# Weights of the gate and slot stages in DRAM rows of 16 KB, and x from tile 8 on in loads of four tiles

## The diff under test

Four things change together. `whh` and `wmid` lie in DRAM as one contiguous row of 16 KB for each partition and load (before two rows of 8 KB). Tiles 8 to 31 of x lie and are loaded by fours: one load of 2 MB, 16 KB a partition, with one semaphore, in place of two loads of 1 MB with a semaphore each. Tiles 0 to 7 are loaded as before, out of rows twice as long. `w1a`, `w1b` and the spilled tiles keep rows of 8 KB.

```diff
@@ -47,7 +47,7 @@
     def din(name, shp, dt=F32):
         return nc.dram_tensor(name, shp, dt, kind="ExternalInput").ap()
 
-    x_d = din("x", [NP, P, 2 * D])
+    x_d = din("x", [NT // 4, P, 4 * D])
     out_d = nc.dram_tensor("out", [NT * P, D], F32, kind="ExternalOutput").ap()
     w1a_d = din("w1a", [2, P, 2 * D])
     w1b_d = din("w1b", [2, P, 2 * D])
@@ -57,8 +57,8 @@
     tau_d = din("tau", [1])
     st_d = din("slotT", [P, 8 * NS])
     spk_d = din("slotP", [P, H])
-    whh_d = din("whh", [3, 2, 2, P, 2 * D])
-    wmid_d = din("wmid", [NG, 2, P, 2 * D])
+    whh_d = din("whh", [3, 2, P, GC * D])
+    wmid_d = din("wmid", [NG, P, GC * D])
     x2_d = nc.dram_tensor("x2", [NSP, P, 2 * D], F32, kind="Internal").ap()
     rows_d = din("rows", [NROW, H])
     bqk_d = din("bqk", [P, 4])
@@ -196,7 +196,7 @@
         xTv = xT[:].rearrange("p (u c t k) -> p u c t k", u=2, t=2, k=P)
 
 
-        s_xin = {a: sem(f"xin{a}") for a in (0, 1, *range(2, NT, 2))}
+        s_xin = {a: sem(f"xin{a}") for a in (0, 1, 2, 4, 6, *range(8, NT, 4))}
         s_wm = [sem(f"wm{g}") for g in range(NG)]
         s_whh = [[sem(f"whh{g}{u}") for u in range(2)] for g in range(3)]
         s_spill = [sem(f"spill{p}") for p in range(NSP)]
@@ -243,7 +243,7 @@
             return (2 if j % 2 else 0) if j < NPAIRED else (4 if j % 4 == 3 else 0)
 
         def xin(j):
-            return s_xin[j if j < 2 else j - j % 2]
+            return s_xin[max(a for a in s_xin if a <= j)]
 
         FIRST, LAST = -4, NP + 6
         SPILL_AT = {4: 0, 5: 1, 6: 2, 7: 3}
@@ -257,8 +257,8 @@
 
         def sp_program(s):
             def load_x(a, n):
-                o = a % 2 * D
-                s.dma_start(out=sb_x[:, a * D:(a + n) * D], in_=x_d[a // 2, :, o:o + n * D]).then_inc(s_xin[a], 16)
+                o = a % 4 * D
+                s.dma_start(out=sb_x[:, a * D:(a + n) * D], in_=x_d[a // 4, :, o:o + n * D]).then_inc(s_xin[a], 16)
 
             load_x(0, 1)
             load_x(1, 1)
@@ -266,10 +266,10 @@
             load_x(4, 2)
             load_x(6, 2)
             s.wait_ge(s_w1a, 16)
-            load_x(8, 2)
+            load_x(8, 4)
             s.wait_ge(s_w1b, 16)
-            for a in range(10, 24, 2):
-                load_x(a, 2)
+            for a in range(12, 24, 4):
+                load_x(a, 4)
             for i in range(FIRST, LAST):
                 if i == NP:
                     s.dma_start(out=bqk[:], in_=bqk_d).then_inc(s_bqk, 16)
@@ -282,8 +282,7 @@
                 if i in GATE_AT and GATE_AT[i] < 2:
                     g = GATE_AT[i]
                     s.wait_ge(s_gate, g + 1)
-                    load_x(24 + 4 * g, 2)
-                    load_x(26 + 4 * g, 2)
+                    load_x(24 + 4 * g, 4)
             s.wait_ge(s_al, NP // 2)
             s.wait_ge(s_si, NT)
             s.wait_ge(s_sqx, NT)
@@ -313,7 +312,7 @@
 
             def load_whh(n):
                 for u in range(2):
-                    load_group(s_whh[n][u], whh_at[n][:, u * GC * D:(u + 1) * GC * D], whh_d[n, u])
+                    load(s_whh[n][u], whh_at[n][:, u * GC * D:(u + 1) * GC * D], whh_d[n, u])
 
             def stats_pow(j):
                 n = group_size(j)
@@ -376,10 +375,10 @@
                         g.wait_ge(s_x3, 2 * p + 2)
                     elif n < 2:
                         g.wait_ge(s_gate, 3)
-                    load_group(s_wm[n], slot(n), wmid_d[n])
+                    load(s_wm[n], slot(n), wmid_d[n])
                 if i == NP:
                     g.wait_ge(s_cum, NT)
-                    load_group(s_wm[7], slot(7), wmid_d[7])
+                    load(s_wm[7], slot(7), wmid_d[7])
                 scale2(2 * i)
                 if 2 * i + 4 >= NPAIRED and 2 * i + 7 < NT and i > 4:
                     stats_pow(2 * i + 6)
...
+    flat = lambda w: np.ascontiguousarray(np.moveaxis(w, -3, -2)).reshape(w.shape[:-3] + (P, GC * D))
+    by_four = lambda w: np.ascontiguousarray(w.reshape(-1, 4, P, D).transpose(0, 2, 1, 3)).reshape(-1, P, 4 * D)
...
```

More of the change, by code:

```diff
@@ L395, in pool_program @@
             g.wait_ge(s_hA, NP)
-            load_group(s_wm[8], slot(8), wmid_d[8])
+            load(s_wm[8], slot(8), wmid_d[8])
             g.wait_ge(s_lg, NP)
-            load_group(s_wm[9], slot(9), wmid_d[9])
+            load(s_wm[9], slot(9), wmid_d[9])
             g.wait_ge(s_si, NT)
-            load_group(s_wm[10], slot(10), wmid_d[10])
+            load(s_wm[10], slot(10), wmid_d[10])
             for n in (11, 12):
                 g.wait_ge(s_pr, n - 10)
-                load_group(s_wm[n], slot(n), wmid_d[n])
+                load(s_wm[n], slot(n), wmid_d[n])
             g.wait_ge(s_norm, 8)
@@ L1084 @@
         np.moveaxis(w.reshape(w.shape[:-3] + (2, 2, P, D)), -3, -2)).reshape(w.shape[:-3] + (2, P, 2 * D))
-    by_pair = lambda w: np.ascontiguousarray(w.reshape(NP, 2, P, D).transpose(0, 2, 1, 3)).reshape(NP, P, 2 * D)
+    flat = lambda w: np.ascontiguousarray(np.moveaxis(w, -3, -2)).reshape(w.shape[:-3] + (P, GC * D))
+    by_four = lambda w: np.ascontiguousarray(w.reshape(-1, 4, P, D).transpose(0, 2, 1, 3)).reshape(-1, P, 4 * D)
     wihT = f["Wih"].T
@@ L1097 @@
         "slotP": np.concatenate([f["slot_init"][:, :H], f["slot_init"][:, H:]], axis=0),
-        "whh": twos(np.stack([_chunks(whhT[:, g * D:(g + 1) * D]) for g in range(3)]).reshape(3, 2, GC, P, D)),
-        "wmid": twos(wmid.reshape(NG, GC, P, D)),
+        "whh": flat(np.stack([_chunks(whhT[:, g * D:(g + 1) * D]) for g in range(3)]).reshape(3, 2, GC, P, D)),
+        "wmid": flat(wmid.reshape(NG, GC, P, D)),
         "rows": np.concatenate([f["bhh"], f["bih"]] + [f[k] for k in ("bv", "bvp", "ln_g", "ln_b", "bo")])
@@ L1104 @@
     }
-    in_maps = [dict(shared, x=by_pair(x[c])) for c in range(NCORES)]
+    in_maps = [dict(shared, x=by_four(x[c])) for c in range(NCORES)]
     res = run_bass_kernel_spmd(nc, in_maps, core_ids=list(range(NCORES)))
```

## The program it belongs to

```python
# per batch element: x is (4096, 1024) f32
a   = cumulative_mean(layernorm(x), axis=tokens)      # uniform causal attention
x2  = x + layernorm(a)
y   = layernorm(x2)                                   # the input of the slot layer
h   = gelu(concat([y, slot_mean]) @ w1 + b1)          # 2048 -> 512
lg  = (h @ w2 + b2) / (abs(tau) + 0.1)                # 64 slots
alpha = top-8 softmax of lg                           # (4096, 64)
si  = alpha.T @ y / sum(alpha)                        # (64, 1024)
S   = gru(si @ Wih.T + bih, slots @ Whh.T + bhh)      # "gates": r, z, n
S   = layernorm(S + attention(S; wq, wk, wv))         # 64 slots among themselves
o   = (alpha @ (S @ wvp + bvp)) @ wo + bo
out = x2 + layernorm(o)
```

## The kernel as it stood

| what | us |
|---|---|
| median of 3 runs | 295.19 (292.94 to 295.32) |
| the profiled execution | 293.31, span of its slowest core 291.8 (cores 283.9 to 291.8) |
| PE busy in that span | 209.1 |
| DVE busy | 201.3 |
| ACT busy | 170.9 |
| POOL busy | 160.7 |
| the two large DMA queues, share of 16 engines | q0 (GpSimd's) 46.4%, q1 (SyncE's) 42.7% |

### One profiled run, no edit

The page is one execution under the profiler, slowest core; times in us unless marked ns, Lnnn a source line. Parts: engine busy times, 40 slices in busy tenths (PEclk is TensorE's granted clock), DMA queues, the critical chain, the costliest instruction groups (busy, mean ns, idle before and its releaser), DMA issues.

```text
span 291.8 us, 5411 instructions; the slowest of 8 cores (283.9 to 291.8 us)
## 1 busy us (share of the span) xinstructions
PE 209.1 (72%) x1591; PEld 115.0 (39%) x1591; DVE 201.3 (69%) x407; ACT 170.9 (59%) x303; POOL 160.7 (55%) x234
## 2 busy tenths in 40 slices
PE   0033569885998997993799997998777946888600
PEld 0000236553574664761475766764343310111000
DVE  0487668898999899883888686633635119999930
ACT  0034538765686896886189898841320169999900
POOL 2553888694588686889539977320100016666510
PEclk9999979998899999999599999999999985555555
DMA  6999999999999999999994771709999697999996
GB/s 98 317 219 211 219 196 242 252 255 253 250 245 268 232 265 238 292 248 162 174 166 66 142 139 39 146 10 173 163 168 207 177 410 293 345 343 349 348 364 267
DMA packets 15535, 65.28 MB, mean 224 GB/s; under 512 B 2086, under 2 KB 2598, under 8 KB 12562
## 3 DMA queue, kind: packets, MB, share of 16 engines
q0 software_dynamic: 6000, 22.22, 46.4%
q1 hardware_dynamic: 8640, 42.28, 42.7%
q10 hardware_dynamic: 866, 0.44, 0.7%
HBM read 66.17 MB, written 20.97 MB: 299 GB/s over the span
## 4 chain that ended last, share of the span: by engine, by line
DVE 25%; PE 23%; DMA 19%; issue 13%; ACT 9%; POOL 5%; DVEq 1%; SPq 0%; ACTq 0%; POOLq 0%
DMA sb_x<-x 19%; DVE sb_x L638 12%; PE R L804 5%; PE R L883 4%; DVE bn L417 3%; PE R L923 3%; DVE bn L418 3%; ACT htb L672 3%; ACT junk L666 2%; PE R L866 2%; POOL x1b L332 1%; PE R L846 1%; ACT junk L656 1%; PE R L1009 1%; PE R L797 1%
## 5 line engine op out<-in xcount | busy, mean ns | idle before, releaser
L804 PE MATMUL R<-xT,w1a_s 128*128 128x256 bf16 x512 | 63.0, 278 | 6.1 <-DVE xT L442 6.1
L804 PEld LDWEIGHTS R<-xT,w1a_s 128*128 128x128 bf16 x512 | 49.7, 100 | 21.2 <-issue 12.1
L435 DVE SCALAR_TENSOR_TENSOR sb_x<-R,sqs,sb_x 128x1024 f32<-128x1024 f32 x32 | 40.9, 1279 | 13.7 <-POOL sqs L339 13.7
L656 ACT ACTIVATE junk<-R,ce 128x1024 bf16<-128x1024 f32 x32 | 35.8, 1120 | 23.7 <-PE R L787 23.6
L353 POOL TENSOR_SCALAR x3b_s<-sb_x,nm,vr 128x1024 bf16<-128x1024 f32 x32 | 38.2, 1194 | 20.2 <-PE R L846 14.6
L666 ACT ACTIVATE junk<-sb_x,nb 128x1024 bf16<-128x1024 f32 x32 | 37.0, 1158 | 15.4 <-DVE sb_x L435 15.1
L638 DVE SCALAR_TENSOR_TENSOR sb_x<-R,sqs,sb_x 128x1024 f32<-128x1024 f32 x32 | 38.9, 1283 | 3.6 <-POOL sqs L410 3.6
L332 POOL TENSOR_SCALAR x1b<-sb_x,nm,r 128x1024 bf16<-128x1024 f32 x32 | 38.2, 1202 | 0.2 <-POOL r L323 0.2
L1022 PE MATMUL R<-svd,aT 64*128 64x512 bf16 x64 | 29.3, 578 | 11.2 <-DVE sb_x L638 8.8
L765 ACT ACTIVATE x1b<-R 128x1024 bf16<-128x1024 f32 x32 | 32.8, 1024 | 3.9 <-PE R L1022 1.0
L417 DVE BATCH_NORM_STATS2 bn<-sb_x 128x6 f32<-128x512 f32 x32 | 21.8, 681 | 16.3 <-DMA sb_x<-x 16.0
(11 more groups left out here) (148 smaller groups left out, 299.2 us busy)
## 6 DMA issues: line engine op xcount, KB each, us to landing
sb_x<-x SPq DMA_DIRECT2D x19, 1024.0 KB, 24.1
out<-sb_x SPq DMA_DIRECT2D x32, 512.0 KB, 8.2
wsl<-wmid POOLq DMA_DIRECT2D x5, 1024.0 KB, 22.8
sb_x<-whh POOLq DMA_DIRECT2D x4, 1024.0 KB, 51.0
x<-sb_x SPq DMA_DIRECT2D x4, 1024.0 KB, 54.4
sb_x<-wmid POOLq DMA_DIRECT2D x4, 1024.0 KB, 14.1
msl<-wmid POOLq DMA_DIRECT2D x3, 1024.0 KB, 16.2
wsl<-whh POOLq DMA_DIRECT2D x2, 1024.0 KB, 64.7
```

Source lines behind the costliest of these rows:

```text
L435: v.scalar_tensor_tensor(xs(j), RR[j % 2][:], s2[:, j:j + 1], xs(j), op0=OP.mult, op1=OP.add).then_inc(s_x2, 1)
L656: a.activation(junk[:, 0:D], RR[j % 2][:], AF.Square, scale=1.0 / 32.0, bias=c_e2[:, j:j + 1], accum_out=sq[:, j:j + 1]).then_inc(s_sqc, 1)
L804: t = e.matmul(ob, w1a[:, dc * H + jc * P:dc * H + (jc + 1) * P], xT[:, (8 * (i % 2) + dc) * 2 * P:(8 * (i % 2) + dc + 1) * 2 * P], start= ...
```

## Timing with the edit

The edit cost 1.4% of the run time.

The changed kernel took 297.62 us (median of 4 runs, 296.15 to 299.89); the kernel before, timed beside it, 295.25 us (292.94 to 304.96). The ratio is 1.0144, with a 95% interval of 1.0097 to 1.0192; it is the one on record for undisturbed runs alone, which leaves out the run of 304.96 us, and not the quotient of the two medians, which is 1.008. The profiled execution took 297.6 us; its slowest core is core 0 with a span of 296.1 us.

A forecast was written before the change was run, and what follows sets the result against it. The prediction took transfers to bound the kernel up to about 140 us; +6 us for the new wait and -3 us for faster transfers made +3 us, so 298 us, 292 to 303 in 8 cases of 10.

The forecast's parts named there:

- +6 us for a new wait: Tile 28's statistics on VectorE: one semaphore for four tiles lets them start only when tiles 30 and 31 land, 6 us later.
- -3 us for faster transfers: Full DMA engines: longer rows raise speed by 2 to 3 per cent over about 130 us, giving 3 us.
- the stall at tile 24 runs into the one at tile 28 and is not added: VectorE: tile 24, at 113.02 us before, waits for its second pair at about 120.4; no extra cost beyond tile 28's.
- bound by its transfers up to 140 us: Kernel up to about 140 us: transfers bound it, with DMA engines full (1.01) from 115 to 138 us.
- little room: VectorE behind tile 28's start: busy 19.03 of 22 us, so it can hardly make up the later start.
- The slot stage's weights: Loads of the slot stage's weights: not on the chain of waits, so they give nothing.

## Afterwards

### Why the forecast was right, and which of its terms held

The forecast was a sum of two terms, +6 us for a new wait and -3 us for faster transfers, on 295 us; it said 298 us, and 297.62 were measured. The first term is shown. The second is not, so that the sum came so close is partly luck.

**The main cause is the wait for four tiles at once.** Tile 24, and on some cores tile 28, may start only when 2 MB have landed where 1 MB was enough. In the changed kernel's trace tile 24 waits 0.42 to 6.58 us on the eight cores (0 before), and the two longest cores, with 296.1 and 294.0 us, waited 11.10 and 6.52 us at the two tiles together. Two runs show that this is the cause. With that wait alone put into the kernel before, all transfers untouched, the time was 1.0227 (1.0172 to 1.0283) of the kernel before, against 1.0144 (1.0097 to 1.0192) for the whole change. With the last eight tiles put back into pairs, whose rows are 8 KB again too, and all other parts of the change kept, it was 1.0016 (0.9971 to 1.0061).

**The term for the wait, +6 us, had the right size.** It was read from the landings of the two pairs, 138.2 and 144.2 us. The wait alone cost 301.33 - 295.12 = 6.2 us between the medians, 295.12 * 0.0227 = 6.7 us by the ratio. In the changed kernel's trace tile 28 starts at 144.78 us on the slowest core, 6.5 us later than on the slowest core before (138.25). That the stall at tile 24 runs into the one at tile 28 and is not added held on this core: it waited 6.58 us at tile 24, and tile 28 still started only when its load landed. On five of the eight cores it did not go so: tile 28 did not wait at all there, and the stall at tile 24 was the whole of it.

**The term for faster transfers, -3 us, is not shown, and its reason does not hold.** The forecast gave longer rows 2 to 3 per cent more speed over about 130 us, since it held the kernel to be bound by its transfers up to 140 us. On the chain before, transfers of x take only 13.06 us at the start and 43.38 us from 94.77 on; between them the chain runs over VectorE, GpSimd, TensorE and ScalarE. And the transfers hardly got faster: the packet time of both queues, in the mean of the eight cores, went from 260.6 to 259.8 us, 0.3 per cent. The last load of the slowest core landed at 144.7 us, no earlier than the last pair of the slowest core before (144.2). In the mean of the cores the last tiles of x did land 3 us earlier (136.5 us, against 139.8 for the last pair before), but with loads of four and all rows left at 8 KB they landed earlier still, at 131 to 135 us. So the larger loads are enough to bring x forward, and at the price of the other queue: there TensorE waited up to 5.2 us for the third gate's weights. A likely reason is that tiles 10 and 11 are now asked for with tiles 8 and 9, about 10 us before `w1b` lands; that is not shown.

**What was given back came behind the wait.** Tile 28 starts 6.5 us later on the slowest core, but its span is only 4.3 us longer (296.1 against 291.8). From the start of tile 28 to the end the two longest cores took 151.3 and 151.9 us, and 153.6 and 153.0 before. The forecast saw little room there. What made up these 2 us is not shown, and since the intervals of the wait alone and of the whole change overlap, the runs do not show a gain clear of noise either.

**What the forecast did not see: how the two queues share the engines.** Between 44 and 70 us, on core 4, the kernel before passed 578 rows of weights and 577 other rows, 2.22 and 4.21 MB as written. Only the weights in rows of 16 KB gave 406 and 368 rows, but 2.98 and 2.75 MB: x came late from tile 12 on, and the kernel took 1.0172 of the time. Only x in long rows gave 422 rows of weights and 364 others, 1.63 and 5.44 MB: the gates' weights came late, TensorE waited up to 8.2 us for a part of them, and the kernel took 1.0387. With the same loads of four and all rows at 8 KB it took 1.0173, so the length of x's rows alone cost some 2 per cent there. Both together restore the balance, 2.18 and 4.19 MB. The Trainium skill, in "DMA: Bandwidth & Descriptors", section "Queues, rings and completion order", says that a DMA engine serves the queues that have work in turn and changes over only at packet boundaries. Row counts within 16 per cent of each other agree with that, if a turn passes equally many rows of both queues; how many rows pass at one turn, no run here shows.

**Where the rows still differ, the start pays, and it is absorbed.** `w1b` keeps rows of 8 KB while tiles 8 to 11 come in rows of 16 KB beside it. The bias product, the first matmul that needs `w1b`, started at 39.6 to 42.8 us in place of 36.2 to 39.4 (means of the cores 40.9 and 38.2). With x alone in loads of four and rows of 16 KB the mean was 40.5 us, and with the same loads in rows of 8 KB it was 38.4, so the row length did that, not the larger load. How it did is not shown: between 29 and 44 us on core 4 the weights' queue fell from 78.6% of the engines to 63.9%, but with loads of four in rows of 8 KB it had only 53.8% there, and the product still was in time. The delay cost little: the kernel with the last eight tiles in pairs kept a bias product at 38.1 to 41.4 us and took 1.0016 of the time. No run takes the delay out of the changed kernel and nothing else. With tiles 8 to 11 put back into two pairs the product was back at 37.2 to 40.0 us, but tile 12 then waited 5.05 to 7.57 us, tiles 24 and 28 did not wait, and the time was 1.0085 (1.0055 to 1.0115).

**The slot stage's weights** (`wmid`) were forecast to give nothing, since they are not on the chain of waits; the chain after the change still holds no transfer of `wmid` among the lines that it names. No run changed them alone.

### What to carry to other kernels

Where transfers arrive just in time, one semaphore for a larger load is a new wait: compare when the last piece of it lands with when the first piece is needed, on the slowest core, and keep the loads at the grain in which the data are used. Here two queues kept the DMA engines full, and the length of their rows set the split between them: in such a kernel change it in both or in neither. What one queue gained the other lost, so look for the price of a gain in the waits of the other one.

### What the runs showed of the hardware

- Two busy queues passed about equal numbers of rows (within 16 per cent) with rows of 8 and of 16 KB: 578 and 577, 299 and 279, 406 and 368, 422 and 364 in the same 26 us of four kernels on core 4. The split of the bytes followed the row lengths.
- Rows of 16 KB were hardly faster than rows of 8 KB: with 11344 transfers of rows in place of 14640 for the same bytes, the packet time of both queues was 259.8 us in the mean of the eight cores, 260.6 before, and that of the weights' queue 137.2, 136.7 before.
- The cores of one execution get their transfers at quite different times: tiles 28 to 31 of the changed kernel landed between 132.6 and 144.7 us, and the last core sets the time.
